# A graph network's third layer laid out group by group

## The diff under test

The conditions `linear` go, so layer 2 gets the same plan as layer 0: 48 iterations (384 groups) in straight-line code on all engines, thirteen blocks' parts put at steps of this plan, and the last iteration and block in the loops. Gathers of the 384 groups take their indices straight from the list. The selection, its transposed copy, its widened copy, the receivers' rows and the sums are cut to the span granted to the group (8 to 80 columns by the table SPANS) in the straight-line part. Cut to its core:

```diff
-    NIT = ITERS - 1 - FIRST if linear else 0
+    NIT = ITERS - 1 - FIRST
-    STEPS = NG if layer == 0 else PIECES * len(PANELS) if dense else 0
+    STEPS = PIECES * len(PANELS) if dense else NG
-    for b in range(NB - 1 if linear else 0):
-        if layer == 0:
+    for b in range(NB - 1):
+        if not dense:
             first_step[b] = (BLOCK_ENDS[b] - FIRST) * PER
...
             # gpsimd
-                if mlp:
-                    with pool.Fori(0, load_passes(pool)) as p:
-                        with pool.Fori(0, ITERS - 1) as i:
-                            for g in range(PER):
-                                gather(p * ITERS + i, g)
-                        for g in range(PER):
-                            gather(p * ITERS + (ITERS - 1), g, padding=(ITERS * PER - PER + g) * GE >= E)
-                else:
-                    for q in range(NG):
-                        gather_group(q)
+                for q in range(NG):
+                    gather_group(q)
...
             # sync
+                def load_rcv_group(q, base):
+                    span = span_of(q)
+                    sp.wait_ge(pre_ready, q + 1)
+                    sp.dma_start(rcv[q % SLOTS][0:span, :], table[1][bass.ds(base, span), :]
+                                 ).then_inc(rcv_in[q % PER], 16)
...
                 if mlp:
+                    for q in range(NG):
+                        if q % PER == 0:
+                            bases = load_ordered(SP_ENGINE, q)
+                        load_attr_group(q)
+                        load_rcv_group(q, bases[q % PER])
...
             # scalar
+                    for q in range(LAST_STEP):
+                        if q in part_at:
+                            node_part(*part_at[q])
+                        if q + 2 < NG:
+                            copy_flipped((q + 2) // PER, (q + 2) % PER, span_of(q + 2))
+                        if q < NG:
+                            relu(q // PER, q % PER)
+                        if q + 2 < NG:
+                            widen((q + 2) % PER, span_of(q + 2))
...
             # vector
+                    for q in range(LAST_STEP):
+                        if q % PER == 0 and q < NG:
+                            next_bases = load_ordered(DVE_ENGINE, q)
+                        if q < NG:
+                            add_sender(q // PER, q % PER)
+                        if q + 3 < NG:
+                            select_group(q + 3)
+                        if 0 < q <= NG:
+                            add_sums((q - 1) // PER, (q - 1) % PER, bases[(q - 1) % PER], span_of(q - 1))
...
+                        if q in part_at:
+                            if part_at[q][0] == 0:
+                                dve.wait_ge(acc_added, min(q, NG) + 2)
+                            node_part(*part_at[q])
...
             # tensor
-                        nc.tensor.transpose(sel_ps[:, u * P:(u + 1) * P], sel_bf[j][:, u, :], ident_bf[:, :])
+                        nc.tensor.transpose(sel_ps[0:span, u * P:(u + 1) * P], sel_bf[j][:, u, 0:span],
+                                            ident_bf[:, :])
...
-                                                sel_t[g % 2][:, u * P:(u + 1) * P], rcv[j][:, :],
+                                                sel_t[g % 2][0:span, u * P:(u + 1) * P], rcv[j][0:span, :],
...
+                    for q in range(LAST_STEP):
+                        if q in part_at:
+                            node_part(*part_at[q])
+                        if q + 2 < NG:
+                            flip_group(q + 2)
+                        if q + 1 < NG:
+                            hidden_group(q + 1)
+                        if q < NG:
+                            sum_up(q // PER, q % PER, span_of(q))
```

More of the change, by code:

```diff
@@ L836, in layer_phase @@
     final = layer == 3
-    linear = not mlp
     dense = layer in (1, 3)
@@ L887, in layer_phase @@
     static_blocks = len(first_step)
-    LAST_STEP = max(list(part_at) + [STEPS + PIECES - 1]) + 1 if linear else 0
+    LAST_STEP = max(list(part_at) + [STEPS + PIECES - 1]) + 1
     idx_in = [sem(name + f"idx_in{g}") for g in range(PER)]
@@ L1073, in load_bases, with load_ordered @@
                     for v in values]
-        def load_ordered(group):
+        def load_ordered(engine_type, group):
             _, values = nc.values_load_multi_w_load_instructions(
-                env["ordered_row"][0:1, bass.ds(group, PER)], engines=[DVE_ENGINE], min_val=0, max_val=NPAD,
+                env["ordered_row"][0:1, bass.ds(group, PER)], engines=[engine_type], min_val=0, max_val=NPAD,
                 skip_runtime_bounds_check_because="the table holds nodes, or the spare columns behind them")
@@ L1084, in run @@
             n_passes = load_passes(eng)
[L1085 to L1088, removed]
+            last_block = load_last_block(eng)
+            first = load_first(eng)
+            first_block = load_first_block(eng)
+            schedule = control["schedule"]
             with eng.Fori(0, n_passes) as p:
@@ L1108, in _ @@
                 of = table[0] if mlp else table
[L1110 to L1120, removed]
                 def gather_group(q):
@@ L1141, in gather_slot @@
                         ).then_inc(gathered[g], 16)
-                if mlp:
-                    with pool.Fori(0, load_passes(pool)) as p:
-                        with pool.Fori(0, ITERS - 1) as i:
-                            for g in range(PER):
-                                gather(p * ITERS + i, g)
-                        for g in range(PER):
-                            gather(p * ITERS + (ITERS - 1), g, padding=(ITERS * PER - PER + g) * GE >= E)
-                else:
-                    for q in range(NG):
-                        gather_group(q)
-                    last = load_last(pool)
-                    with pool.Fori(0, load_passes(pool)) as p:
-                        with pool.Fori(0, last) as i:
-                            for g in range(PER):
-                                gather_slot(NIT + p * ITERS + i, p * ITERS + i, g)
+                for q in range(NG):
+                    gather_group(q)
+                last = load_last(pool)
+                with pool.Fori(0, load_passes(pool)) as p:
+                    with pool.Fori(0, last) as i:
+                        for g in range(PER):
+                            gather_slot(NIT + p * ITERS + i, p * ITERS + i, g)
             @block.sync
@@ L1206, in load_attr_group @@
                     j = g % SLOTS
-                    sp.wait_ge(attr_ready, q + 1)
+                    sp.wait_ge(flipped if mlp else attr_ready, q + 1)
                     if group == full:
@@ L1235, in _ @@
                         load_piece(s)
-                first = sp.snap(load_first(sp)) if linear else 0
+                first = sp.snap(load_first(sp))
                 for g in range(PER):
@@ L1252, in _ @@
                 if mlp:
-                    bases = load_bases(SP_ENGINE, 0, 0, SLOTS)
+                    for q in range(NG):
[3 more added lines that the diff above has]
+                        load_rcv_group(q, bases[q % PER])
+                    bases = load_bases(SP_ENGINE, 0, first * PER, SLOTS)
                     for g in range(SLOTS):
-                        load_attr(0, 0, g, bases[g])
+                        load_attr(NIT, first, g, bases[g])
                     sp.sem_inc(branch_begun, 1)
-                last = load_last(sp) if linear else ITERS
+                last = load_last(sp)
                 with sp.Fori(0, load_passes(sp)) as p:
@@ L1261, in _ @@
                         i = nc.s_assert_within(first + j, min_val=0, max_val=ITERS - 1,
-                                               skip_runtime_bounds_check_because="first + last is ITERS"
-                                               ) if linear else j
+                                               skip_runtime_bounds_check_because="first + last is ITERS")
                         bases = load_bases(SP_ENGINE, p, i * PER + SLOTS, highest=NPAD) if mlp else [None] * PER
@@ L1277, in _ @@
                                 load_attr(n + 1, following, g + SLOTS - PER, bases[g])
-                runs = (sp.value_load(control["runs"][0:1, 0:1], min_val=1, max_val=MAX_PASSES * ITERS)
-                        if linear else load_passes(sp) * ITERS)
+                runs = sp.value_load(control["runs"][0:1, 0:1], min_val=1, max_val=MAX_PASSES * ITERS)
                 if build:
@@ L1313, in place_attr, with copy_flipped @@
                                    attr[j][:, :].rearrange("p (u f) -> p u f", u=TILES)).then_inc(attr_ready, 1)
-                def copy_flipped(n, g):
+                def copy_flipped(n, g, span=P):
                     act.wait_ge(flipped, n * PER + g + 1 + SLOTS)
@@ L1318, in copy_flipped, with widen @@
                     nc.scalar.copy(attr_t[g % 2][:, :], attr_ps)
-                    nc.scalar.copy(sel_t[g % 2][:, :], sel_ps).then_inc(flip_ready, 1)
```

(69 more changed lines are left out.)

## What the kernel has to compute

```python
h = jnp.maximum(_layernorm(x, axis=-1), 0.0)
# layer 2: nodes = h, edges = edge_attr_32, senders = src, receivers = dst
concat = jnp.concatenate([nodes[senders], nodes[receivers], edges], axis=-1)
hidden = jax.nn.relu(concat @ W1 + b1)              # 160 -> 128
messages = hidden @ W2 + b2                         # 128 -> 64
aggregated = jax.ops.segment_sum(messages, receivers, num_segments=n_nodes)
aggregated = aggregated / jnp.maximum(degree, 1.0)[:, None]
x = x + aggregated + (nodes @ Wn + bn)
```

## The kernel as it stood

| | |
|---|---|
| median of three runs | 7194.75 us |
| the profiled execution, its span | 7193.92 us, 7192.1 us |
| mean granted TensorE clock | 0.742 |
| TensorE matmul, weight load busy | 66%, 42% |
| VectorE, ScalarE, GpSimd busy | 34%, 29%, 56% |
| first and last gather of layer 2 | 3657.05 and 6304.42 us |

### Profiler output for the unedited kernel

The page is one execution under the profiler, slowest core; times in us unless marked ns, Lnnn a source line. Parts: engine busy times, 40 slices in busy tenths (PEclk is TensorE's granted clock), DMA queues, the critical chain, the costliest instruction groups (busy, mean ns, idle before and its releaser), DMA issues. The chain is left out here.

```text
span 7192.1 us, 86379 instructions
## 1 busy us (share of the span) xinstructions
PE 4718.8 (66%) x24800; PEld 3024.2 (42%) x24815; DVE 2438.1 (34%) x6392; ACT 2059.9 (29%) x3761; POOL 4002.5 (56%) x4125
## 2 busy tenths in 40 slices
PE   6566666665666666888546666666656666668876
PEld 3343443333333332444335555555545555433433
DVE  6544333333434333434222222222222222233232
ACT  5333333333566550010112222222222222210000
POOL 0466666666666555655245665555555555546653
PEclk8656667767667667888667887787777777778886
DMA  5433333323333335655222222222222222245552
GB/s 212 146 69 72 73 74 78 79 74 79 98 103 109 104 98 177 211 193 201 66 52 62 65 64 60 61 62 60 59 58 58 60 60 58 59 139 207 192 204 75
DMA packets 626790, 724.54 MB, mean 101 GB/s; under 512 B 235557, under 2 KB 526858, under 8 KB 607084
## 3 DMA queue, kind: packets, MB, share of 16 engines
q1 hardware_dynamic: 427578, 506.86, 21.5%
q0 software_dynamic: 130976, 185.66, 11.7%
q10 hardware_dynamic: 67986, 28.96, 1.5%
HBM read 518.59 MB, written 201.58 MB: 100 GB/s over the span
## 5 line engine op out<-in xcount | busy, mean ns | idle before, releaser
L1117 POOL DMA_INDIRECT layer_msg<-snd_table,layer_idx x1565 | 1480.4, 946 | 1309.7 <-DMA rel_table<-first_rows 442.7
L1128 POOL DMA_INDIRECT layer_msg<-rel_table,idx_rel x1536 | 1560.1, 1016 | 847.2 <-issue 420.8
L1811 PE MATMUL layer_sum_ps<-layer_sel,layer_msg 128*128 128x128 f32 (+14 forms) x8192 | 1143.3, 293 | 1002.0 <-ACT layer_msg L1328 487.4
L1835 PE MATMUL layer_unit_ps<-layer_frame_hot,layer_low_hot 128*128 128x350 bf16 (+9 forms) x3792 | 1112.5, 440 | 761.0 <-ACT layer_frames L1348 468.4
L1811 PEld LDWEIGHTS layer_sum_ps<-layer_sel,layer_msg 128*97 128x97 f32 (+2 forms) x8192 | 1074.5, 210 | 1174.2 <-issue 579.0
L1348 ACT CAST layer_frames<-layer_unit_ps 128x700 fp8e4<-128x700 f32 (+9 forms) x1268 | 952.8, 784 | 1351.7 <-remote 548.3
L1128 POOL DMA_INDIRECT layer_msg<-h_table,idx_src x896 | 850.0, 949 | 676.2 <-issue 237.9
L1851 PE MATMUL layer_panel_ps<-layer_piece,layer_pairs 128*128 128x504 fp8e4 (+9 forms) x3920 | 960.7, 401 | 119.5 <-issue 99.0
L1835 PEld LDWEIGHTS layer_unit_ps<-layer_frame_hot,layer_low_hot 128*128 128x128 bf16 x3792 | 394.3, 124 | 1309.7 <-issue 628.5
L1851 PEld LDWEIGHTS layer_panel_ps<-layer_piece,layer_pairs 128*128 128x128 f16 x3920 | 393.4, 103 | 626.4 <-issue 264.5
L1522 DVE TENSOR_TENSOR layer_msg<-layer_pre_ps,layer_msg 128x512 f32<-128x512 f32 x392 | 270.2, 689 | 1121.6 <-remote 609.3
(11 more groups left out here) (236 smaller groups left out, 3794.0 us busy)
## 6 DMA issues: line engine op xcount, KB each, us to landing
layer_piece<-counts SPq DMA_DIRECT2D x48, 1575.0 KB
layer_attr<-in_edge_attr_dram SPq DMA_DIRECT2D x790, 64.0 KB
rel_table<-first_rows SPq DMA_DIRECT2D x98, 512.0 KB, 2.7
layer_piece<-counts SPq DMA_DIRECT2D x24, 1500.0 KB
layer_piece<-counts SPq DMA_DIRECT2D x16, 1593.8 KB
layer_rcv<-rcv_table SPq DMA_DIRECT2D x396, 64.0 KB
layer_msg<-snd_table,layer_idx POOLq DMA_INDIRECT x1565
layer_piece<-counts SPq DMA_DIRECT2D x16, 1543.8 KB
```

Of the source, the lines that this page charges most:

```text
L1117: nc.gpsimd.indirect_dma_start(msg[g][:, u, 0:2 * D if dense else width], None, of, bass.IndirectOffsetOnAxis(ap=idx_slot[g][:, u:u + 1], ...
L1128: nc.gpsimd.indirect_dma_start(msg[g][:, u, 0:2 * D if dense else width], None, of, bass.IndirectOffsetOnAxis(ap=idx[:, at:at + 1], axis=0 ...
L1811: last = nc.tensor.matmul(sum_ps[g % 2][0:sums, 0:span], msg[g][:, u, c0:c1], sel[j][:, u, 0:span], start=n_part == 0, stop=n_part == len( ...
L1835: last = nc.tensor.matmul(unit_ps[unit % 2][:, half * 512:half * 512 + cols], low_hot[k % HOT][:, 2 * (r % 2) + v, :], frame_hot[j][:, v, ...
```

## On the chip

The edit saved 1.4% of the run time.

The changed kernel takes 7100.08 us (median of 8 runs, 7088.38 to 7108.47); the kernel before took 7195.42 us beside it. The ratio is 0.9864, 95% interval 0.9849 to 0.9880: 1.4% faster, some 95 us, where 245 us were forecast. The profiled execution has a span of 7087.9 us and a mean granted TensorE clock of 0.672, where it was 0.742.

What follows compares the result with a forecast made beforehand. The prediction took layer 2 to be paced by GpSimd's gathers: 7195 - 200 (hidden blocks) + 8 (drain and refill) - 50 (faster pace) = about 6950 us, range 6840 to 7040.

Steps and rivals of the forecast that it cites:

- gathers pace the layer: Layer 2: GpSimd's gather stream, not an engine's arithmetic, sets the pace; 1.55 us a gather, TensorE busy only 63%.
- a step has 6.2 us for about 4 us of TensorE work: Layer 2, groups with block parts placed between them: TensorE's work fits within a group's gather time, hiding twelve blocks.
- the prediction's way to a slower group: Straight-line streams on five engines slow layer 2's groups to 7 us: 307 us given back, about 7310 us; slower, chance 0.04.
- do not set the pace: Layer 2's narrow selections shorten sums and selection copies without setting the pace; they may quicken buffer release a little.
- some 17 us: Layer 2, first twelve node blocks: each costs this much as everything serialises behind it, about 220 us in all.
- nearly all of it: Layer 2's first twelve blocks, put between groups in five parts over five steps, are almost wholly hidden: -200 us.
- save only small transfers: Layer 2's gathers taking indices straight from the list: only small transfers saved, no separate term in the sum.
- a quicker release of buffers: Layer 2's message buffers may be released sooner, towards layer 0's 1.46 us a gather (-140 us); a third counted.
- -50 us for a faster pace: Layer 2's gathers: a third of the 140 us that layer 0's pace would give over 1,536 gathers.
- new drain and refill: Layer 2, between the exposed thirteenth and fourteenth blocks: adds about 8 us.

## Afterwards

### Why the prediction was wrong, point by point

The main cause of the small gain is the narrowing. With the selections, transposes, hidden product and sums cut to the columns that a group can reach (8 to 80 of 128), TensorE's granted clock between 3800 and 4400 us was 0.50, its lower level of 1.2 GHz, and a group took it 6.46 us without a gap. With everything 128 wide in the same layout (the wide layout), the clock was 0.79, a group took 5.90 us at the pace of the gathers, and the kernel took 6945.66 us instead of 7100.08: the narrow operands cost 154 us of a gain that would have been 249.

- That gathers pace the layer and TensorE has slack: right for the kernel before, and for the wide layout (5.90 us a group, TensorE busy 69%). Not for the changed kernel. The step that failed was "a step has 6.2 us for about 4 us of TensorE work": the 4 us were measured with the clock at 0.81, and I kept them while changing what TensorE was given. At the lower level a round is 6.46 us, longer than the gathers' 5.90. Long straight-line streams that load the transfer engines, the prediction's way to a slower group, are not the reason: with them and wide operands a group took 5.90 us.
- That narrow selections "do not set the pace" and at best help: wrong in sign. Sums narrow alone changed nothing (0.9657 against 0.9656 for all wide); transposes and hidden product narrow cost 0.9% (ratio 0.9743, clock 0.65); all of it together 2.2% (ratio 0.9864 against 0.9656, clock 0.50). Nor do narrow matrices save at the lower level: a full round of TensorE for one group was 6.46 us with 16 wide ones and 6.35 us where only the hidden product's rows were narrow. Both are longer than 5.90 us: what the narrowing cost is the time at the upper level, not a longer round.
- That a finished block costs some 17 us and that putting its parts between groups hides "nearly all of it", 200 us for twelve: right mechanism, wrong size. With the five parts of a block done in one step the kernel took 7030.91 us, 85 us more than with the parts spread. GpSimd did wait 17.58 us at such a block, but the stretch lost only 8.8 us a block; some of a wait like this is made up afterwards, so it may not be summed as it stands. Nor are placed blocks free. From the first block's copy to the thirteenth's a group took 7.00 us in the kernel before and 6.18 in the wide layout, against 6.20 and 5.83 up to the first copy. Estimated from these four rates, a block cost 18 us before and still 8 us when placed, so placing saved about 120 us.
- That direct indices "save only small transfers": wrong. Putting them back through the small buffers slowed the wide layout by 0.7%, about 50 us (6.12 instead of 5.90 us a group). This is where most of the faster pace came from that I had put down to a quicker release of buffers; which part of the hand-over costs it was not separated.
- The -50 us for a faster pace: too small. The wide layout issued 407 gathers in 600 us where the kernel before issued 385, so a group went from 6.23 to 5.90 us, about 129 us over 384 groups (0.337 us each).
- The new drain and refill before the last iteration: +8 us forecast, 6.5 us measured (51.2 against 44.7 us between the last two blocks' copies).

The forecast of 6950 us is what the layout does without the narrowing (6945.66 us), and that close only by luck: the blocks gave less than 200 us and the pace more than 50. Of the 264 us by which the wide layout shortened the 384 groups, the two experiments account for 105 (placing) and 55 to 73 (indices). If the two add, some 90 to 105 us are left, which came with the rest of the layout and were not taken apart.

On the clock, the Trainium skill (TensorE: Matmul & The Clock Gate, The HAM clock gate) says that "the default state is throttled, and activity releases the throttle", with 1.2 and 2.4 GHz as the levels. The two levels agree with this case (a sum of 128 columns took 2.05 or 1.06 us). But that section sets the clock by how busy TensorE has been, and this does not foretell what the changed kernel did, 600 us of unbroken matmuls at 0.50; there the measurement decides.

### What to carry to other kernels

A TensorE time read from a profile holds for the clock it was read at; before narrowing matrices on an engine that has slack, ask what its round takes at the lower level and whether it is then still shorter than the pace of the rest (here 6.46 us against 5.90, and 6.35 for a nearly wide round). Cut operands down only where that shortens something that is waited for, and change the width apart from the layout, since one can hide what the other brings. A wait of 17 us seen at an event is not its price: take the difference of whole stretches with and without it.

### What the runs showed of the hardware

- TensorE can be busy without a gap (by modelled matmul times) and stay at the lower clock level: 600.00 of 600 us busy at a granted clock of 0.50 with narrow transposes, hidden product and sums, 8 to 24 wide there. Each narrowed operand took some of the clock in the same window, in this order: none 0.79, sums 0.76, the hidden product's rows 0.73, transposes and hidden rows 0.65, all three 0.50. The smallest step, that of the sums, shows in every run: the mean clock of the whole kernel was 0.741 to 0.748 with all wide and 0.735 to 0.739 with narrow sums. In the changed kernel the clock came back as the matrices grew: 0.53 from 4400 to 5000 us (24 to 40 columns), 0.59 from 5000 to 5600 (40 to 64), 0.67 from 5600 to 6000 (64 to 72) and 0.77 from 5900 to 6000, at 72 columns; the wide layout had 0.79 to 0.81 in the first three of these stretches. Why narrow matrices are granted less was not found.
- At the lower level narrow matrices are hardly quicker: eight matmuls of a sum took 1.89 us with 16 moving columns and 2.05 us with 128.
- GpSimd pauses after every eight gathers in layer 2 when the gathers set the pace: 2.06 us with indices straight from the list, about 2.6 us in the kernel before, up to 3.1 us with the small index buffers put back. What ends this pause was not found.
